# Two mixture layers on one core: biases through the normalised row, fp16 halves for the second products, and a written-out plan that interleaves both layers

## The chip, the cores and the metric

The kernel runs on one core of one Trainium2 chip. The metric is the time of one execution on the device in microseconds (us), as the median of several runs. TensorE is called PE, its weight loads PEld, VectorE DVE, ScalarE ACT, GpSimd POOL; SyncE (SP) issues most of the DMAs.

## What is computed

The input `x` has 128 graphs of 64 nodes with 128 features. Four residual blocks follow each other, each on a layer-normalised `x`:

```python
x = x + gat(layernorm(x), adj, W, a)            # layer 0: attention over a graph's 64 nodes
x = x + moe0(layernorm(x), ...)                 # shared expert 128->512->128, and 2 of 8 experts 128->512->128
x = x + gcn(layernorm(x), adj, W_t, b_t, W_h, theta)   # layer 1: gate*hom + (1-gate)*het, then elu
x = x + moe1(layernorm(x), ...)                 # 2 of 8 experts 128->256->128
# expert: gelu(x @ W1 + b1) @ W2 + b2
```

The two chosen experts of a row in `moe0` are weighted by a softmax over the two largest router logits, in `moe1` they are added unweighted. The expert of a row is known only when its router has run.

## The kernel before, in words

**Blocks.** The 8,192 rows are 16 blocks of 512 rows (4 columns of 128 partitions). Block work "A" is attention and the norm before `moe0`; block work "C" is the layer-1 graph convolution with the norms around it.

**Routing.** Four blocks make a group. When a group's logits are there, DVE picks two experts per row and gives each copy a slot in a list sorted by expert (`top_two`, `give_slots`, `ranks` on PE). POOL then scatters the group's rows to DRAM, one indirect DMA per 128 rows and choice (`scatter`, L580), and later gathers the experts' results back by the same slots (`gather`, L595). That is 2 layers x 64 columns x 2 choices = 256 scatters and 256 gathers. SP brings the sorted rows back transposed, 512 at a time (L489).

**Units and steps.** A unit is 512 sorted rows; each group and layer has 10 units, and each block has one unit "S" for the shared expert. A step of a unit is one 128-wide slice of the hidden layer: 4 steps for S, 4 in layer 0, 2 in layer 1, so 64 + 160 + 80 = 304 steps. In a step PE does the up product in fp16 high and low halves (weights x 256; three matmuls per tile of 128 rows, L1149 to L1151), after one matmul that adds the bias by a 40-row product over 512 columns (L1142); ACT applies gelu (L694, L691 for S) into fp32; PE does the down product in fp32 (L1189, L1176 for S) into `ps_y`, two steps later (`LAG = 2`). The four tiles of a unit may belong to different experts, so the weights of L1149 to L1151 and L1189 are addressed by registers of PE's queue, worked out by instructions there for every step. After a unit ACT copies `ps_y` to `ysb` (L699) and SP stores it, or DVE adds it to `X` (L1032) for S.

**Beats.** Every engine's program is written out by the same generator, `order`. Time is cut into 40 beats of 10 slots. Beat t holds part 0 of block work t, part 1 of t-1, and so on (`PE_AT`, `ACT_AT`, `DVE_AT`, `POOL_AT`, `SP_AT` give each operation's part and slot); first all 16 A, then all 16 C. FFN steps (`units_in`) and POOL's jobs (`jobs_in`) are spread over a beat's slots; which beat holds which of them is a table written by hand. Each engine runs its list strictly in this order and waits on semaphores.

**Weights.** The 13 weight pieces of the first products are staged in `gy`, split by ACT (L632) and DVE (L712) into halves, one piece per beat. The second weights are loaded as fp32.

Of the kernel before, what the change touches and what calls it, by code (L numbers as in the profile page):

```python
# [15 lines left out]
C = 4  # L16
# [11 lines left out]
LAG = 2  # L28
GROUPS = (4, 4, 4, 4)
SLOTS = 10  # L30

# [3 lines left out]
    "A": ({"xa_tr": 2, "scores": 4, "wh": 4}, {"p_tr": 0, "att": 2}, {"logits_0": 1}, {}),  # L35
    "C": ({}, {"adj_tr": 0, "f": 0, "gate": 1, "het": 3, "hom": 3}, {}, {"logits_1": 2}),
}
ACT_AT = {
    "A": ({"xt_a": 2, "wh_copy": 5, "exp_a": 7}, {"pt_copy": 1, "hi_f": 7}, {}, {}),
    "C": ({"hi_b": 4}, {"at_copy": 1, "tanh_b": 2, "het_copy": 4, "exp_b": 7}, {"hi_g": 6}, {}),  # L40
}
DVE_AT = {
    "A": ({"stats_a": 0, "norm_a": 2, "soft_1": 5, "soft_2": 6, "deg": 7, "num": 8},
          {"attend": 3, "stats_f": 4, "norm_f": 6, "low_f": 8}, {"lg_0": 1}, {}),
    "C": ({"comb": 0, "stats_b": 1, "norm_b": 3, "low_b": 4}, {"f_scale": 2, "mix_1": 5, "mix_2": 6},
          {"elu": 1, "stats_g": 2, "norm_g": 5, "low_g": 6}, {"lg_1": 2}),
}
POOL_AT = {
    "A": ({"rstd_a": 1}, {"rstd_f": 5}, {}, {}),
# [3 lines left out]
    "A": ({"adj_next": 9}, {"tr_f": 8}, {}, {}),  # L53
    "C": ({"adj_bd": 0, "tr_b": 5}, {}, {"tr_g": 7}, {}),
}
ROUTE_AT = {"top": 4, "ranks": 7, "slots": 8, "w_tanh": 8}


def mk_adj_ffn_kernel(
# [9 lines left out]
    NG = len(GROUPS)  # L69
    assert gpt == 2 and sum(GROUPS) == NB  # L70

    START = [sum(GROUPS[:g]) for g in range(NG)]
    GROUP_OF = [g for g in range(NG) for _ in range(GROUPS[g])]
    COLS = [C * n for n in GROUPS]
    COLS_MAX = max(COLS)
    UNITS = [-(-(2 * n * P // T + E - 1) // TPU) for n in COLS]
    TILES = [n * TPU for n in UNITS]
    TILES_MAX = max(TILES)
    ROUTES = [(layer, g) for layer in range(2) for g in range(NG)]


    SEQ = [("A", b) for b in range(NB)] + [("C", b) for b in range(NB)]
    BEATS = len(SEQ) + 8
    units_in = [[] for _ in range(BEATS)]
    jobs_in = [[] for _ in range(BEATS)]
    outs_in = [[] for _ in range(BEATS)]
    route_in = [[] for _ in range(BEATS)]

    def spread(items, table, beats):
        for n, item in enumerate(items):  # L90
            table[beats[n * len(beats) // len(items)]].append(item)

    def routed(layer, g):
        return [("F", layer, g, n) for n in range(UNITS[g])]

    def scatters(layer, g):
        return [("scatter", layer, g, j, k) for j in range(COLS[g]) for k in range(2)]

    def gathers(layer, b):
        return [("gather", layer, b, c, k) for c in range(C) for k in range(2)]  # L100

    for b in range(NB):
        units_in[b + 2].append(("S", b))
    for g in range(NG):
        last = START[g] + GROUPS[g] - 1
        route_in[last + 2].append((0, g))
        route_in[NB + last + 3].append((1, g))
        spread(scatters(0, g), jobs_in, list(range(last + 3, last + 6)))
        spread(routed(0, g), units_in, list(range(last + 7, last + 11)))
    for b in range(NB):  # L110
        jobs_in[NB + b - 1].extend(gathers(0, b))
    spread(routed(1, 0), units_in, [26, 27, 28])
    spread(routed(1, 1), units_in, [29, 30, 31])
    spread(routed(1, 2), units_in, [33, 34, 35])
    spread(routed(1, 3), units_in, [37])
    spread(scatters(1, 0), jobs_in, [23, 24, 25])
    spread(scatters(1, 1), jobs_in, [27, 28])
    spread(scatters(1, 2), jobs_in, [31, 32])
    spread(scatters(1, 3), jobs_in, [35])
    for g, beats in enumerate(((29, 30, 31, 32), (33, 34, 36, 36), (36, 36, 36, 36), (38, 38, 38, 38))):  # L120
        for b in range(GROUPS[g]):
            jobs_in[beats[b]].extend(gathers(1, START[g] + b))
            outs_in[min(beats[b] + 1, BEATS - 1)].append(START[g] + b)

    units = [u for t in range(BEATS) for u in units_in[t]]
# [40 lines left out]
    def order(table):  # L166

        for t in range(BEATS):
            items, jobs = slots_of_beat(t)
            for s in range(SLOTS):  # L170
                for part in (3, 2, 1, 0):
                    if 0 <= t - part < len(SEQ):
# [1107 lines left out]
```

## Time and profile before

| | us |
|---|---|
| three runs | 1105.13, 1100.61, 1104.53 (median 1104.53) |
| the profiled execution | 1101.16, of which the span of the profile is 1099.4 |
| busy in it: PE / PEld / DVE / ACT / POOL | 860.9 / 696.5 / 499.8 / 412.1 / 590.8 |
| mean granted TensorE clock | 0.885 of 2.4 GHz |
| indirect DMAs on POOL: scatters, gathers | 256 x 1012 ns, 256 x 972 ns |

All rows are of one profiled execution, in us from the start of its span. A busy time counts an instruction from its start to its end; matmuls overlap each other in the pipeline, so the pitch between starts says what one costs in a row of them. "idle before ... <-X" is the time the engine stood before the instruction, and what ended it.

### The profile page before, as it was taken

How to read it: one execution, taken by the hardware profiler on the slowest of the kernel's cores; microseconds unless marked ns; L12 is line 12 of the kernel's file. 1: busy time of each engine (PE TensorE's matmuls, PEld its weight loads, DVE VectorE, ACT ScalarE, POOL GpSimd, SP SyncE). 2: the span in 40 equal slices, each digit the busy share in tenths (PEclk: the TensorE clock that was granted, in tenths of full speed). 3: DMA queues.
4: the chain of work that ended last, by engine and by line, in shares of the span. 5: the costliest groups of instructions: out<-in, count | busy, mean ns of one | idle time of the engine just before them, and what ended most of it. 6: DMA issues, size and time to landing. Idle time of an engine off the chain costs nothing.

```text
span 1099.4 us, 23443 instructions
## 1 busy us (share of the span) xinstructions
PE 860.9 (78%) x8032; PEld 696.5 (63%) x8032; DVE 499.8 (45%) x1885; ACT 412.1 (37%) x642; POOL 590.8 (54%) x611
## 2 busy tenths in 40 slices
PE   5576786999999999999999998796498716917900
PEld 3465564888888888878777786674376605815800
DVE  5768777434363332744456444473148331301111
ACT  2344444444544443444444454352144312302300
POOL 2012662542234644566634677357663777577775
PEclk9989787999999999999999999798679756967955
DMA  8632423343323335355454454573465325726742
GB/s 234 156 96 49 131 84 79 66 88 74 79 47 70 83 90 104 86 114 114 103 104 86 107 120 94 103 141 99 103 114 131 92 79 107 170 91 130 150 134 71
DMA packets 248751, 114.62 MB, mean 104 GB/s; under 512 B 163450, under 2 KB 239284, under 8 KB 248644
## 3 DMA queue, kind: packets, MB, share of 16 engines
q1 hardware_dynamic: 232260, 79.54, 34.0%
q0 software_dynamic: 16384, 33.59, 11.0%
q8 instruction: 75, 1.23, 0.5%
q14 instruction: 32, 0.26, 0.1%
HBM read 32.33 MB, written 47.19 MB: 72 GB/s over the span
## 4 chain that ended last, share of the span: by engine, by line
PE 54%; POOL 19%; DVE 12%; issue 8%; DMA 5%; ACT 1%; SPq 1%; POOLq 0%; ACTq 0%; DVEq 0%
PE ps_y L1189 15%; POOL gy L595 9%; POOL xs L580 9%; PE ps_h L1149 5%; PE ps_h L1142 5%; PE ps_y L1176 4%; PE ps_h L1151 4%; PE ps_h L1150 4%; DMA xt_f<-xhl 3%; PE ps_s L1046 2%; PE ps_s L1224 2%; PE ps_y L1183 1%; PE ps_s L1078 1%; PE ps_s L1246 1%; PE ps_h L1123 1%
## 5 line engine op out<-in xcount | busy, mean ns | idle before, releaser
L580 POOL DMA_INDIRECT xs<-xhl,slot_u x256 | 259.2, 1012 | 116.7 <-issue 73.4
L595 POOL DMA_INDIRECT gy<-ys,slot_u x256 | 248.8, 972 | 92.0 <-issue 74.3
L694 ACT ACTIVATE h<-ps_h 128x512 f32<-128x512 f32 x240 | 140.7, 596 | 369.0 <-PE ps_h L1151 364.6
L1189 PE MATMUL ps_y<-w2p,h 128*128 x1280 | 177.7, 283 | 0.1
L1142 PE MATMUL ps_h<-is_of,brow 40*128 40x512 f16 x240 | 97.0, 404 | 97.2 <-DMA xs_t<-xs 80.3
L1189 PEld LDWEIGHTS ps_y<-w2p,h 128*128 128x128 f32 x1280 | 155.8, 192 | 6.4 <-issue 0.5
L1149 PE MATMUL ps_h<-xs_t,w1p_h 128*128 128x128 f16 x640 | 118.0, 223 | 0.0
L1150 PE MATMUL ps_h<-xs_t,w1p_h 128*128 128x128 f16 x640 | 116.4, 220 | 0.0
L1151 PE MATMUL ps_h<-xs_t,w1p_l 128*128 128x128 f16 x640 | 116.3, 220 | 0.0
L1142 PEld LDWEIGHTS ps_h<-is_of,brow 40*128 40x128 f16 x240 | 22.4, 93 | 126.1 <-issue 100.2
L1189 PE MATMUL ps_y<-w,h 128*128 x640 | 97.3, 301 | 0.0
L1189 PEld LDWEIGHTS ps_y<-w,h 128*128 128x128 f32 x640 | 84.3, 206 | 4.7 <-issue 1.2
L1149 PEld LDWEIGHTS ps_h<-xs_t,w1p_h 128*128 x640 | 62.5, 98 | 36.6 <-issue 36.6
L1176 PEld LDWEIGHTS ps_y<-w2s,h 128*128 128x128 f32 x512 | 71.8, 209 | 8.0 <-issue 2.2
L1176 PE MATMUL ps_y<-w2s,h 128*128 128x128 f32 x512 | 76.6, 298 | 0.0
L570 POOL TENSOR_TENSOR rs_f<-var_f,neg_half 128x4 f32<-128x4 f32 x16 | 16.8, 1049 | 106.1 <-DVE var_f L748 106.1
L1038 DVE TENSOR_TENSOR X<-X,gy 128x512 f32<-128x512 f32 x16 | 11.1, 693 | 127.2 <-DMA gy<-ys,slot_u 127.2
L1149 PE MATMUL ps_h<-xs_t,w_h 128*128 128x128 f16 x320 | 67.3, 241 | 0.0
L1150 PE MATMUL ps_h<-xs_t,w_h 128*128 128x128 f16 x320 | 66.9, 240 | 0.0
L1151 PE MATMUL ps_h<-xs_t,w_l 128*128 128x128 f16 x320 | 66.8, 239 | 0.0
L691 ACT ACTIVATE h<-ps_h,cols 128x512 f32<-128x512 f32 x64 | 43.9, 686 | 52.3 <-PE ps_h L1125 51.6
L1150 PEld LDWEIGHTS ps_h<-xs_t,w1p_h 128*128 x640 | 63.0, 99 | 0.0
(197 smaller groups left out, 1691.8 us busy)
## 6 DMA issues: line engine op xcount, KB each, us to landing
ys<-ysb SPq DMA_DIRECT2D x80, 256.0 KB
xs<-adj_b SPq DMA_DIRECT2D x2, 2560.0 KB, 16.6
X<-in_x SPq DMA_DIRECT2D x16, 256.0 KB, 3.3
xs<-xhl,slot_u POOLq DMA_INDIRECT x256
gy<-ys,slot_u POOLq DMA_INDIRECT x256
result<-X SPq DMA_DIRECT2D x16, 256.0 KB, 3.4
adj_a<-in_adj SPq DMA_DIRECT2D x16, 128.0 KB, 3.1
gy<-in_L_ffn_W1p SPq DMA_DIRECT2D x8, 256.0 KB, 4.4
```

Source lines behind the costliest of these rows:

```text
L580: pool.indirect_dma_start(xs_d[r % 2], bass.IndirectOffsetOnAxis(ap=slot_u[:, r, k, j:j + 1], axis=0), xhl[:, r % 2, j, :], None).then_inc ...
L595: pool.indirect_dma_start(gy[:, n % 2, k, c, :], None, ys_d[layer, GROUP_OF[b]], bass.IndirectOffsetOnAxis(ap=slot_u[:, r, k, c0 + c:c0 + ...
L691: act.activation(h32[b % 4][:], ps_h[b % 2][:], ACT.Gelu, bias=cols[:, k:k + 1], scale=1.0 / WSCALE).then_inc(gelu, 1)
L694: act.activation(h32[b % 4][:], ps_h[b % 2][:], ACT.Gelu, scale=1.0 / WSCALE).then_inc(gelu, 1)
L1046: ins = pe.transpose(bank[:, c * P:(c + 1) * P], src[:, c * P:(c + 1) * P], ident[:])
L1142: pe.matmul(h[:], brow[:, B1[layer] + k * P:B1[layer] + (k + 1) * P], chosen, start=True, stop=False, skip_group_check=True)
L1149: pe.matmul(h[:, t], wh, xs[:, 0, t], start=False, stop=False, skip_group_check=True)
L1150: pe.matmul(h[:, t], wh, xs[:, 1, t], start=False, stop=False, skip_group_check=True)
L1151: ins = pe.matmul(h[:, t], wl, xs[:, 0, t], start=False, stop=i == TPU - 1, skip_group_check=True)
L1176: ins = pe.matmul(o, h32[q % 4][:, c * P:(c + 1) * P], w2s[:, k, :], start=False, stop=last, skip_group_check=True)
L1189: ins = pe.matmul(o, h32[q % 4][:, c * P:(c + 1) * P], w, start=False, stop=last, skip_group_check=True)
L1224: ins = pe.matmul(s1[:, t], pt_a[:, t], wh_a[:, t], start=True, stop=True)
```

## The change

1. **Biases of the first products.** Of a normalised row the 128 features sum to 0, so the last one follows from the others. The change stores 1.0 in the last feature (the norm writes 127 columns) and replaces each weight matrix by weights relative to its last row, with the bias as the new last row. This is made once on PE: one fp32 matmul with a constant matrix `rel`, and one of a single row for the bias, 14 pieces of 512 columns. The bias matmul L1142 of every step, that of the gate (L1076) and the bias operand of gelu for S go.
2. **Second products in fp16 halves.** gelu is applied twice, into fp32 (`h32`) and into fp16 (`hhi`); DVE subtracts (`hlo = h32 - hhi`); PE does three fp16 matmuls in place of each fp32 one. W2's 13 pieces are split as W1's are. `ps_h` has 3 buffers (before 2), `LAG` is 3.
3. **The plan.** 46 beats. A function `plan()` fills them: at most 16 POOL jobs a beat, routed units until 8 steps are reached (and one S unit from beat 4 to 19), a group's units once its scatters are in an earlier beat, C blocks once gathered. Layer-0 groups are of 3, 4, 5 and 4 blocks. A is spread over four parts rather than three. `xhl` has 10 places of one block; three scatter buffers instead of two.
4. **Smaller things.** Scores s1 + s2 are summed in PSUM by PE; `norm` is applied to the transposed adjacency by four ACT copies, and `f` is copied by ACT instead of DVE (L1008 goes); elu adds min(exp(o), 1) and max(o, 0) to X, and the -1 is added at the end (L845 goes); the separate small PSUM bank goes. Weight pieces are handled four a beat.

```diff
-LAG = 2
-GROUPS = (4, 4, 4, 4)
+LAG = 3
+GROUPS = ((3, 4, 5, 4), (4, 4, 4, 4))
+STEPS_IN_BEAT = 8
+JOBS_IN_BEAT = 16
+PIECES_IN_BEAT = 4
+PLACES = 10
+XS = 3
...
+            if not todo_a or sum(k == "C" for k, _ in held) < 1:
+                gathers("C", 0, todo_c[:2], 2)
+            for n, r in enumerate(ROUTES):
+                while scatters[r] and routed_at[r] < t and len(jobs_in[t]) < JOBS_IN_BEAT:
+                    if n >= XS and done_at.get(ROUTES[n - XS], t) >= t:
+                        break
+                    jobs_in[t].append(scatters[r].pop(0))
+                    scattered_at[r] = t
+            gathers("E", 1, todo_e, 2)
+            steps = 0
+            if shared and part0.get(("A", shared[0]), t) + 4 <= t:
+                units_in[t].append(("S", shared.pop(0)))
+            for l, g in ROUTES:
+                while ffn[l, g] and not scatters[l, g] and scattered_at[l, g] < t and steps < STEPS_IN_BEAT:
+                    units_in[t].append(ffn[l, g].pop(0))
...
+            def weight_rel(n):
...
+                pe.wait_ge(stage_in[n % STAGES], STAGED[n])
+                pe.wait_ge(bias_in[i % LASTS], 16 * (i // LASTS + 1))
...
+                    pe.matmul(o, rel, src, start=True, stop=False)
+                    pe.matmul(o, last_place, bias.rearrange("u (c d) -> u c d", c=C), start=False, stop=True)\
+                      .then_inc(w_rel, 1)
...
                     act.wait_ge(up, b + 1)
+                    need(act, h_low, b - 1)
+                    act.activation(h32[b % 2][:], ps_h[b % 3][:], ACT.Gelu, scale=1.0 / WSCALE)
                     need(act, down, b - 3)
...
+                    act.activation(hhi[b % 4][:], ps_h[b % 3][:], ACT.Gelu, scale=1.0 / WSCALE).then_inc(gelu, 1)
...
+                if name == "low":
+                    dve.wait_ge(gelu, b + 1)
+                    need(dve, down, b - 3)
+                    dve.tensor_tensor(hlo[b % 4][:], h32[b % 2][:], hhi[b % 4][:], ALU.subtract).then_inc(h_low, 1)
...
-                need(pe, gelu, q - 1)
-                h = ps_h[q % 2]
+                need(pe, gelu, q - 2)
+                h = ps_h[q % 3]
...
-                chosen = is_of[0:BR, r, 0, m * TPU:(m + 1) * TPU].unsqueeze(2).to_broadcast([BR, TPU, T])
-                pe.matmul(h[:], brow[:, B1[layer] + k * P:B1[layer] + (k + 1) * P], chosen, start=True, stop=False,
-                          skip_group_check=True)
...
-                pe.wait_ge(gelu, q + 1)
+                pe.wait_ge(h_low, q + 1)
...
+                        e = experts[n][c * P // T]
+                        wh = w2_h[u[1]][:, bass.ds(e, 1), k, :].rearrange("p e d -> p (e d)")
+                        wl = w2_l[u[1]][:, bass.ds(e, 1), k, :].rearrange("p e d -> p (e d)")
+                    pe.matmul(o, hhi[q % 4][:, t], wh, start=False, stop=False, skip_group_check=True)
+                    pe.matmul(o, hlo[q % 4][:, t], wh, start=False, stop=False, skip_group_check=True)
+                    ins = pe.matmul(o, hhi[q % 4][:, t], wl, start=False, stop=last, skip_group_check=True)
```

## Rows read from the trace of the kernel before

**Rows 1.** The page: busy times, and PE, its clock and POOL in 40 slices

```profile
PE 860.9 (78%) x8032; PEld 696.5 (63%) x8032; DVE 499.8 (45%) x1885; ACT 412.1 (37%) x642; POOL 590.8 (54%) x611
...
PE   5576786999999999999999998796498716917900
...
POOL 2012662542234644566634677357663777577775
PEclk9989787999999999999999999798679756967955
```

**Rows 2.** Stretches: us, busy PE, PEld, DVE, ACT, POOL, PEclk, DMA share, GB/s

```profile
0.00:155.00 155.00, 104.96 (x664) 81.94 (x665) 109.25 (x437) 62.03 (x90) 50.01 (x74) 0.90 0.49 131
155.00:425.00 270.00, 258.97 (x2411) 210.84 (x2411) 126.04 (x503) 120.29 (x189) 110.57 (x108) 0.97 0.34 76
425.00:616.00 191.00, 182.65 (x1912) 149.92 (x1911) 97.08 (x371) 84.67 (x135) 105.11 (x103) 0.97 0.47 97
616.00:885.00 269.00, 214.15 (x2093) 173.74 (x2090) 131.39 (x485) 104.93 (x163) 173.68 (x173) 0.86 0.51 112
885.00:1099.00 214.00, 100.12 (x961) 80.07 (x961) 36.09 (x90) 40.16 (x65) 151.43 (x156) 0.71 0.50 117
```

**Rows 3.** Chain that ended last: start, us, what; landmarks of beats and units

```profile
67.78 1.03 DVE xn_f L753 x4
...
84.83 1.03 DVE xn_f L753 x4
...
206.32 1.00 PE ps_s L1212 x8
...
217.38 1.09 PE ps_y L1189 x8
226.01 1.09 PE ps_y L1189 x8
...
272.75 1.00 PE ps_s L1212 x8
...
495.97 1.77 PE ps_s L1246 x8
...
551.91 1.46 PE ps_s L1246 x8
```

**Rows 4.** Groups on POOL from 950 to the end: busy, mean ns, idle before

```profile
L595 POOL DMA_INDIRECT gy<-ys,slot_u x80 | 77.0, 963 | 24.4 <-issue 24.4
L580 POOL DMA_INDIRECT xs<-xhl,slot_u x32 | 31.1, 972 | 18.0 <-issue 9.5 <-PE ps_h L1151 8.5
```

**Rows 5.** PE's timeline through one layer-0 step

```profile
220.44 0.39 PE L1142 MATMUL ps_h<-is_of,brow 40*128 40x512 f16 x1
220.76 0.23 PE L1149 MATMUL ps_h<-xs_t,w1p_h 128*128 128x128 f16 x1
...
221.44 1.11 PE L1189 MATMUL ps_y<-w2p,h 128*128 x8
222.48 0.39 PE L1142 MATMUL ps_h<-is_of,brow 40*128 40x512 f16 x1
```

**Rows 6.** Register instructions of PE's queue (PEldq), lines 1149, 1151, 1189, 511.0 to 513.2

```profile
L1149 PEldq FUSED_REGOPS  x4: 46/48/51, 511.3 to 512.1; - x4
...
L1151 PEldq ALU_OP  x4: 32/32/32, 511.4 to 512.2; - x4
...
L1189 PEldq FUSED_REGOPS  x4: 37/40/42, 512.4 to 512.8; - x4
```

**Rows 7.** Groups on ACT and DVE: busy, mean ns, idle before

```profile
L694 ACT ACTIVATE h<-ps_h 128x512 f32<-128x512 f32 x240 | 140.7, 596 | 369.0 <-PE ps_h L1151 364.6
...
L759 DVE TENSOR_TENSOR xhl_b<-xn_b,xhl_b 128x512 f16<-128x512 f32 x16 | 11.2, 702 | 65.0 <-ACT xhl_b L636 65.0
```

**Rows 8.** Groups on POOL from 616 to 885, with DVE working beside it

```profile
L580 POOL DMA_INDIRECT xs<-xhl,slot_u x78 | 80.8, 1036 | 23.3 <-issue 23.3
L595 POOL DMA_INDIRECT gy<-ys,slot_u x79 | 77.2, 978 | 37.7 <-issue 21.9 <-DVE X L1040 12.9 <-DVE X L819 2.9
```

More of the change, by code:

```diff
@@ L83, in mk_adj_ffn_kernel @@
[L83 to L123, printed above, removed]
+    NG = len(GROUPS[0])
@@ new lines, in mk_adj_ffn_kernel @@
+    assert gpt == 2 and all(sum(sizes) == NB for sizes in GROUPS)
+    ALL = [(layer, g) for layer in range(2) for g in range(len(GROUPS[layer]))]
+    SIZE = {(layer, g): GROUPS[layer][g] for layer, g in ALL}
+    START = {(layer, g): sum(GROUPS[layer][:g]) for layer, g in ALL}
+    GROUP_OF = [[g for g, n in enumerate(sizes) for _ in range(n)] for sizes in GROUPS]
+    COLS = {r: C * SIZE[r] for r in ALL}
+    COLS_MAX = max(COLS.values())
+    UNITS = {r: -(-(2 * COLS[r] * P // T + E - 1) // TPU) for r in ALL}
@@ L125, in mk_adj_ffn_kernel @@
+    PLACE = {}
+    BEATS = plan()
+    prep_in = [list(range(t * PIECES_IN_BEAT, min((t + 1) * PIECES_IN_BEAT, PIECES))) for t in range(BEATS)]
     units = [u for t in range(BEATS) for u in units_in[t]]
@@ L143, in stream @@
             yield q, ("up", q)
+            if q and q - 1 not in flush_after:
+                yield q, ("low", q - 1)
+            if q in flush_after:
+                yield q, ("low", q)
             waiting.append(q)
@@ L169, in order @@
             items, jobs = slots_of_beat(t)
+            for b in outs_in[t]:
+                yield "store", b
             for s in range(SLOTS):
                 for part in (3, 2, 1, 0):
-                    if 0 <= t - part < len(SEQ):
+                    if 0 <= t - part and SEQ[t - part]:
                         kind, b = SEQ[t - part]
@@ L184, in order @@
                     yield item
-            for b in outs_in[t]:
-                yield "store", b
-    BANKS = {"xa_tr": 0, "f": 0, "p_tr": 1, "adj_tr": 1, "scores": 2, "gate": 2}
+    BANKS = {"xa_tr": 0, "wh": 0, "f": 0, "het": 0, "p_tr": 1, "att": 1, "adj_tr": 1, "hom": 1, "scores": 2, "gate": 2,
+             "logits_0": 2, "logits_1": 2, "ranks": 2}
     before_in_bank, latest = {}, {}
@@ new lines, in weight_piece @@
+                i = FIRSTS.index(n)
+                need(sp, w_rel, i - LASTS + 1)
+                if kind == "g":
+                    for k, src in ((THETA, theta), (WH, W_h), (WT, W_t)):
+                        sp.dma_start(stage[:, k], src).then_inc(done, 16)
+                    sp.dma_start(bias_row(n)[:, WT * D:(WT + 1) * D], b_t.rearrange("(u d) -> u d", u=1))\
+                      .then_inc(bias_in[i % LASTS], 16)
+                    return
+                for j in range(loads(n)):
+                    src = W1s if kind == "s" else W1p[e] if kind == "p" else W1[e + j]
+                    k = src.shape[1] // P
+                    sp.dma_start(stage[:, j * k:(j + 1) * k], src.rearrange("d (k p) -> d k p", p=P)).then_inc(done, 16)
@@ L510, in _ @@
                     else:
-                        sp.wait_ge(xs_zero, 1 + 32)
+                        for k in range(XS):
+                            sp.wait_ge(xs_zeroed[k], 16 * 3)
                     for h in range(gpt):
@@ L889, in first_of_equal @@
                                       ALU.is_equal).then_inc(r_top, 1)
-                logits = lg[:, r % 2, 0:n, :]
-                last = START[g] + GROUPS[g] - 1
+                logits = lg[:, layer, 0:n, :]
+                last = START[layer, g] + SIZE[layer, g] - 1
                 dve.wait_ge(small_got, SMALL[f"logits_{layer}", last] + 1)
@@ L1060, in bank_free @@
             def bank_free(name, b):
                 prev = before_in_bank[name, b]
-                if prev:
-                    done = {"xa_tr": a_whs, "f": b_hets, "p_tr": a_x1, "scores": a_s2, "gate": b_tanh}
-                    if prev[0] == "adj_tr":
-                        pe.wait_ge(b_mix, MIX * prev[1] + C)
-                    else:
-                        pe.wait_ge(done[prev[0]], prev[1] + 1)
-            def by_token(bank, b, w, bias=False):
+                if not prev:
+                    return
@@ new lines, in bank_free @@
+                was, n = prev
+                if was in ("logits_0", "logits_1", "ranks"):
+                    pe.wait_ge(small_got, SMALL[prev] + 1)
+                elif was == "hom":
+                    pe.wait_ge(b_mix, MIX * n + C)
+                else:
+                    done = {"xa_tr": a_xt, "wh": a_whs, "f": b_fn, "het": b_hets, "p_tr": a_pt, "att": a_x1,
+                            "adj_tr": b_at, "scores": a_s2, "gate": b_tanh}
+                    pe.wait_ge(done[was], n + 1)
```

691 lines of the change are left out of this document (380 added, 311 removed).

## The prediction

> **What bounds the kernel now.** I read the page first [rows 1]: no engine is busy throughout. PE is at nine tenths or more from about 190 to 600 us and thins out after 700, where POOL rises. The table by stretches [rows 2] says it in numbers, and by the generator's lists the stretches are these: up to 155 beats 0 to 7 (attention alone), to 425 beats 8 to 16, to 616 nearly to beat 24, to 885 beat 32, then the tail. From 155 to 616 PE is busy 96% of the time: PE sets the pace. In the head nothing is full; DVE is the busiest at 109 of 155. After 885 POOL does 151 of 214, and what looks idle on it is mostly the 0.3 us between two indirect DMAs: 80 gathers took 77.0 + 24.4, so 1.27 us each, scatters the same [rows 4]. At that price 512 jobs are 650 us, and the end is POOL's. The chain gives the pitch of beats [rows 3]: 17.1 us in the head (67.78 to 84.83); 66.4 us for two A beats (L1212 at 206.32 and 272.75) that hold 5 routed units, 2 S units and 2 blocks; 55.9 for two C beats with 5 routed units (495.97 to 551.91). A routed unit of layer 0 takes 8.63 (217.38 to 226.01).
>
> **PE, the F steps.** A step is 2.04 us (220.44 to 222.48): 0.32 until the bias matmul is through, 0.68 for 12 fp16 matmuls (0.056 each), 1.04 for 4 fp32 down products [rows 5]. The change takes out the 0.32 and makes the down product 12 fp16 matmuls, 0.67. The array then needs 1.35 a step, 5.7 a unit with the output bias (0.33). But the addresses of the chosen experts' weights come from register instructions in the same queue [rows 6]: 8 for an up product, from 511.3 to 512.2, so 0.12 us each, then 4 for a down, 512.4 to 512.8. These 1.4 us are hidden under 2.04 now. The new down product has a high and a low weight, so 8 of them, and a step has 16 x 0.12 = 1.92; a unit 7.7, with 0.65 for its expert loads, waits and output bias 8.35. What covered them, the bias columns and the slow fp32 passes, is what is removed. Ends: 5.7 if the queue runs ahead under other work, 10.4 if nothing overlaps (4 x (1.92 + 0.67)); I take 8.35, as these instructions now overlap array work without a pause. So a routed unit gains 0.3 us, not 2.9.
>
> **PE, the rest.** Two A beats less 5 units leave 23.2, 11.6 a beat for S and A; S saves 4 x 0.28 in its down products and the scores add 0.2: 10.7. C beats leave 6.4 a beat, less the gate's 4 bias matmuls, an estimate of 0.6 from today's 8.63 unit, which has 4 like them in its last 0.5: 5.8. Two units a beat are 16.7. So an A beat of the new plan (12 steps) is 27.4, a C beat 22.5, with S 27.6. The 28 fp32 matmuls that make the relative weights lie in beats 0 to 3, where PE has room.
>
> **DVE, ACT.** `low` is 304 x 0.69 (nearest row: L759, same shapes and types, 11.2 / 16) = 210 us; the second gelu 304 x 0.596 = 181 [rows 7]. Taken off DVE are L1008 and L845, 18 us together at most, and little else. In A beats DVE is at 126.0 / 9 = 14.0 now [rows 2] and goes to 14.0 + 12 x 0.69 = 22.3; in C beats 97.1 / 6.7 = 14.5 to 19. ACT goes from 13.4 to about 20.5 (24 gelus are 14.3). Both fit under 27.4, neither is free: DVE and ACT now stand in the ring up, gelu, low, down, three steps deep; with `LAG` 3 and three buffers it has some 6 us of slack. The `low` waits for gelu in DVE's list, and norms and attention queue behind it. Four ACT copies for one, between 0.6 (as now) and 4 x 0.6 a block: hidden, ACT has 7 us a beat.
>
> **SP.** Its list gets 14 pieces' bias rows, each waiting for PE to have used the one three before; so the loads of x for blocks 2 and 3 stand behind PE's beat 1. Price between 0 and a beat of 17 us; I take 4, within the head. Zero rows rise from 2 to 3 buffers, in nine parts; they end before the first C. Loading them costs no engine.
>
> **The plan, worked through.** 46 beats. Jobs: none in beats 8, 9, 13, 14 and 23, 8 in 7, 18, 22 and 28, 16 in the others from 6 to 44. When beat 24 starts, 184 jobs are done and 328 to come; the last routed units of layer 1 are in beat 42, and beats 40 to 44 are gathers.
> - Beats 0 to 7: DVE's 109 plus 19 weight pieces and 16 `low` at 0.69, less 1 for two S sums that move out and 4 for the parts that come a beat later: 128. Ends 128 (DVE never waits) and 182 (waits as now, 0.70 busy). I take 152: the logits no longer wait for that block's transpose in the beat before.
> - Beats 8 to 15: 8 x 27.8 = 222, PE-bound with 0.4 for routing.
> - Beats 16 to 23: 27.8, 23 (POOL: 16 x 1.27 + 2.6), 28.2 x 2, 23.5 x 3, 26 = 204; 8 more for three engines above 0.8: 212.
> - From beat 24: 328 x 1.27 = 417, 20 norms' powers at 1.3 = 26, the half empty beat 28 12, last landing and store 6: 461. Today's POOL stands still for another 38 - 22 = 16 us in its 79 gathers from 616 to 885 [rows 8]; I take 16 in all, as there is nearly always another group's job to issue: 477.
>
> Sum 1063, with 1.8 outside the span 1065, against 1101.2 of the profiled execution: 36 less. That execution is 3.4 below the median 1104.5, so 1069, I say 1070.
>
> One rule speaks against it. Scatters last 1036 ns beside a working DVE [rows 8] and 972 in the tail [rows 4]; that is 0.06 on each of 512, and I have counted it inside the 16 us. The Trainium skill (SBUF — State Buffer, "Who interferes with whom") says that a DVE instruction with two SBUF inputs and a GpSimd instruction that reads SBUF exclude each other, and `low` is such an instruction. The trace agrees in sign (1036 against 972); how long one is held off no row shows.
>
> **Rivals.**
> 1. *The ring becomes the bound (slower).* Place: PE's wait for `low` ahead of each down product, in beats 8 to 34. Three engines at 0.8 or more that wait for each other in order do not reach 1.0 of the busiest; today's stretch 616 to 885 shows 214 of 269, 0.80, that of 155 to 425 0.96 [rows 2]. At 0.90, beats 8 to 15 are 30.4 (+21), 16 to 23 15 more, 24 to 34 some 19 more: 1125. It decides once DVE or ACT makes PE wait over 2.5 us a beat. For: DVE's load rises by half. Against: slack of three steps. Also TensorE's granted clock: 0.97 where PE is full, 0.86 at 0.80, 0.71 in the tail [rows 2]; at 1.2 GHz a step is 2.7, no longer hidden under 1.92. It belongs to this case.
> 2. *The register work hides (much faster).* A unit at 6 to 6.5; then DVE's 22.3 and POOL's 22.9 bind: beats 8 to 15 190, 16 to 23 182, the head 140: 1070 - 74 = 996. Against: twelve such instructions already take 1.4 of 2.04.
> 3. *POOL takes it all (no change).* The new plan has nine beats with no or half the jobs; before starts beat 24 near 620 with 211 jobs done, after with 184. If beat 24 comes at 612, 612 + 477 + 5 = 1094 to the profiled run's 1101, 1099 as median.
> 4. *DVE locks POOL out.* If every job that meets a two-input DVE instruction (a third of them at 40% load) is held half of its 0.69: 328 x 0.33 x 0.35 = 38 less the 8 counted: 1100. This is the page's rule above, as it would work here.
>
> **How the numbers follow.** Forecast (1045 to 1095) 0.38, rival 1 0.27, rival 2 0.17, rival 3 0.11, rival 4 0.07. A measurement here can tell 0.5%, 5.5 us. Faster than 1099: the forecast nearly whole, rival 2, a little of 3 and 4: 0.57; within: 0.13; slower than 1110: rival 1 and the edges of 3 and 4: 0.30. The unknown unit (5.7 to 10.4) and the head (128 to 182) reach to both rivals; with a tenth left out on each side the range is 1005 to 1132.
>
> **What would show it.** Right: PE's pitch from step to step near 2.0 with the array idle "issue" between matmuls; `low` at 0.69; beats 8 to 15 near 28; beat 24 near 586; POOL at 1.27 to 1.3 a job and never idle over 2 us from there. Wrong: steps at 1.5; DVE waits for gelu or PE for `low` among the longest waits; POOL waiting for DVE for more than a few us a beat; scatters well over 1036 ns.

## The result, and the profile after

The changed kernel takes 1062.13 us (median of four runs, 1060.59 to 1068.18), the kernel before, run beside it, 1102.57 (1099.9 to 1105.13): a ratio of 0.9644, 95% interval [0.9608, 0.968]. That is 40 us less; forecast were 1070 and 34. All times below are medians in us; those of experiments are given with the ratio to the kernel before that was run beside them, and differences of some 5 us can't be told from none. To compare two experiments of different calls I take the difference of their ratios, times 1102.

The page of the kernel after: busy times, then PE, DVE, POOL and PE's clock in 40 slices, beside [rows 1].

```profile
PE 775.0 (73%) x9002; PEld 628.3 (59%) x9002; DVE 672.1 (63%) x2131; ACT 565.0 (53%) x1021; POOL 632.1 (60%) x616
...
PE   6877669899998987898897887679608968208700
...
DVE  3668988797778876876786656857565555204311
...
POOL 2010471268711687488833878567877777777775
PEclk9968789999999999899899998889768988659955
```

The stretches of [rows 2], for the kernel after (us, then busy PE, PEld, DVE, ACT, POOL, granted clock, DMA share, GB/s):

```profile
0.00:155.00 155.00, 109.75 (x577) 64.23 (x577) 107.58 (x394) 59.38 (x101) 43.61 (x71) 0.83 0.46 129
155.00:425.00 270.00, 246.60 (x3040) 203.90 (x3037) 216.22 (x684) 189.97 (x333) 141.16 (x124) 0.97 0.43 96
425.00:616.00 191.00, 163.17 (x2169) 141.42 (x2170) 139.46 (x448) 124.76 (x237) 120.28 (x108) 0.94 0.53 103
616.00:885.00 269.00, 192.56 (x2458) 167.54 (x2456) 163.97 (x521) 153.94 (x283) 199.39 (x187) 0.85 0.60 126
885.00:1059.00 174.00, 62.95 (x768) 51.18 (x767) 44.83 (x86) 36.97 (x70) 127.65 (x129) 0.68 0.48 112
```

From 155 to 425 three engines are now well filled where before it was PE alone: DVE went from 126 to 216, ACT from 120 to 190, and PE is still at 0.91. POOL's work moved to the front (141 for 111, then 120 for 105 and 199 for 174), and so its tail is shorter: 128 for 151.

The costliest groups of the kernel after, which answer to [rows 7] and [rows 4]:

```profile
L730 POOL DMA_INDIRECT gy<-ys,slot_u x256 | 267.2, 1044 | 128.1 <-issue 73.3
L1140 DVE TENSOR_TENSOR hlo<-h,hhi 128x512 f16<-128x512 f32 x304 | 207.9, 689 | 181.5 <-ACT hhi L826 180.5
L715 POOL DMA_INDIRECT xs<-xhl,slot_u x256 | 271.8, 1062 | 75.7 <-issue 75.2
L824 ACT ACTIVATE h<-ps_h 128x512 f32<-128x512 f32 x304 | 182.7, 601 | 243.5 <-PE ps_h L1271 157.7
L826 ACT ACTIVATE hhi<-ps_h 128x512 f16<-128x512 f32 x304 | 182.6, 601 | 0.0
```

`low` is at 0.689 as forecast, the gelus at 0.601. The indirect DMAs have grown, scatters from 1012 to 1062 ns and gathers from 972 to 1044.

PE's timeline through one layer-0 step of the kernel after, beside [rows 5] (start, duration; the lines left out are the other matmuls of the same two groups of 12):

```profile
232.60 0.23 PE L1269 MATMUL ps_h<-xs_t,w1p_h 128*128 128x128 f16 x1
...
233.49 0.22 PE L1271 MATMUL ps_h<-xs_t,w1p_l 128*128 128x128 f16 x1
233.63 0.22 PE L1308 MATMUL ps_y<-w2p_h,hhi 128*128 x1
233.69 0.22 PE L1309 MATMUL ps_y<-w2p_h,hlo 128*128 x1
233.79 0.22 PE L1310 MATMUL ps_y<-w2p_l,hhi 128*128 x1
...
234.59 0.23 PE L1269 MATMUL ps_h<-xs_t,w1p_h 128*128 128x128 f16 x1
```

The step is 1.99 (232.60 to 234.59), and between matmuls stand gaps of 0.10 to 0.14 wherever a new address is due (233.69 to 233.79, where the pitch would be 0.056). The instructions that make them, in PE's queue, from 233.5 to 235.5:

```profile
L1308 PEldq ALU_OP  x4: 32/32/32, 233.5 to 234.3; - x4
...
L1310 PEldq ALU_OP  x4: 32/32/32, 233.7 to 234.4; - x4
```

Eight in one down product, as the prediction had it. But not every step is like this. From the last tile of one up product to the last tile of the next, the pitches in the pair of units that starts at 249.0 are 1.64, 1.34, 1.34, 2.54, 2.07, 1.95, 1.98 (first at 249.6), and then 12.95 with the attention and S work. What divides them is whose down product stands in the step. With `LAG` 3 a down product comes three steps after its up product, and the steps before this pair were those of a unit S, whose weights need no register. L1308 in the first three pitches, and in the others:

```profile
L1308 PE MATMUL ps_y<-w2s_h,hhi x12: 219/219/219, 249.7 to 253.2; 128*128 128x128 f16 x12
```

```profile
L1308 PE MATMUL ps_y<-w2p_h,hhi x16: 216/216/229, 254.4 to 261.4; 128*128 x16
L1308 PEldq ALU_OP  x14: 32/32/32, 254.3 to 261.3; - x14
```

A step with S's down product has 8 register instructions, those of its up product, and goes at the array's 1.34; one with a routed down product has 16 and takes 1.95 to 2.07 (2.54 across the start of the next unit, with the load of its expert numbers and an output bias). The queue is little ahead of the array: the first register instruction of an up product runs 0.6 to 1.0 us before its matmul in the four fast steps (248.4 for 249.0, 252.4 for 253.4), and 0.1 before it in the others.

Landmarks to whole us, from the timelines: block 8's first transpose of part 0 ("T8", early in beat 8), that of block 15 ("T15", seven beats later), the start of the adjacency's transposes of beats 17 and 24, and the end of the span.

| us | T8 | T15 | pitch of beats 8 to 15 | beat 17 | beat 24 | end | beat 24 to the end |
|---|---|---|---|---|---|---|---|
| after | 166 | 354 | 26.9 | 402 | 567 | 1059 | 492 |
| forecast for it | | | 27.8 | 402 | 586 | 1063 | 477 |

### The profile page after: what moved, and what is told of

It is laid out like the page before. It is cut to its first block, busy times and chain, and to the rows that moved or that the text cites. A ratio compares the mean times of both kernels' runs of the same rounds, so it can differ in the third digit from the quotient of the medians.

```text
span 1059.0 us, 27360 instructions
## 1 busy us (share of the span) xinstructions
PE 775.0 (73%) x9002; PEld 628.3 (59%) x9002; DVE 672.1 (63%) x2131; ACT 565.0 (53%) x1021; POOL 632.1 (60%) x616
## 4 chain that ended last, share of the span: by engine, by line
POOL 40%; PE 22%; issue 16%; DVE 14%; DMA 5%; ACT 3%; SPq 1%; POOLq 0%; DVEq 0%; ACTq 0%
POOL xs L715 19%; POOL gy L730 17%; PE ps_y L1308 3%; PE ps_h L1269 3%; DVE hlo L1140 3%; PE ps_y L1310 2%; PE ps_y L1309 2%; DMA xs_t<-xs 2%; PE ps_h L1271 2%; PE ps_h L1270 2%; PE ps_h L1181 1%; POOL rs_b L705 1%; DMA xs<-xhl,slot_u 1%; PE ps_h L1180 1%; PE ps_s L1153 1%
## 5 line engine op out<-in xcount | busy, mean ns | idle before, releaser
L730 POOL DMA_INDIRECT gy<-ys,slot_u x256 | 267.2, 1044 | 128.1 <-issue 73.3
L1140 DVE TENSOR_TENSOR hlo<-h,hhi 128x512 f16<-128x512 f32 x304 | 207.9, 689 | 181.5 <-ACT hhi L826 180.5
L715 POOL DMA_INDIRECT xs<-xhl,slot_u x256 | 271.8, 1062 | 75.7 <-issue 75.2
L826 ACT ACTIVATE hhi<-ps_h 128x512 f16<-128x512 f32 x304 | 182.6, 601 | 0.0
L1308 PE MATMUL ps_y<-w2p_h,hhi 128*128 x640 | 133.2, 226 | 26.0 <-DVE hlo L1140 25.3
L1309 PE MATMUL ps_y<-w2p_h,hlo 128*128 x640 | 133.4, 226 | 0.0
L1310 PE MATMUL ps_y<-w2p_l,hhi 128*128 x640 | 133.3, 226 | 0.0
L1308 PEld LDWEIGHTS ps_y<-w2p_h,hhi 128*128 128x128 f16 x640 | 64.2, 100 | 43.4 <-issue 29.9
L1269 PEld LDWEIGHTS ps_h<-xs_t,w1p_h 128*128 x640 | 64.5, 101 | 32.4 <-issue 17.1
L1308 PE MATMUL ps_y<-w_h,hhi 128*128 x320 | 67.3, 230 | 14.8 <-DVE hlo L1140 14.6
L1309 PE MATMUL ps_y<-w_h,hlo 128*128 x320 | 67.3, 230 | 0.0
L1310 PE MATMUL ps_y<-w_l,hhi 128*128 x320 | 67.3, 230 | 0.0
```

The source lines that it names most:

```text
L715: pool.indirect_dma_start(xs_d[r % XS], bass.IndirectOffsetOnAxis(ap=slot_u[:, r, k, j:j + 1], axis=0), xhl_of(layer, START[layer, g] + j ...
L730: pool.indirect_dma_start(gy[:, n % 2, k, c, :], None, ys_d[layer, GROUP_OF[layer][b]], bass.IndirectOffsetOnAxis(ap=slot_u[:, r, k, c0 + ...
L826: act.activation(hhi[b % 4][:], ps_h[b % 3][:], ACT.Gelu, scale=1.0 / WSCALE).then_inc(gelu, 1)
L1140: dve.tensor_tensor(hlo[b % 4][:], h32[b % 2][:], hhi[b % 4][:], ALU.subtract).then_inc(h_low, 1)
L1269: pe.matmul(h[:, t], wh, xs[:, 0, t], start=True, stop=False)
L1308: pe.matmul(o, hhi[q % 4][:, t], wh, start=False, stop=False, skip_group_check=True)
```

## The experiments

### Four ways to take or give one part

**e1: the register work away.** The experts of a unit are written as constants, so no weight is addressed by a register and no expert is loaded; PE's matmuls are all there, with other experts' weights than the router chose.

```diff
-                    _, experts[n] = nc.values_load_multi_w_load_instructions(
...
+                    experts[n] = [(m + i) % E for i in range(TPU)]
```

> The changed kernel with the expert of each tile a constant: the loads of the expert numbers and the 16 register instructions of a routed step go. It leaves out the choice of the expert's weights; all matmuls, gelus, subtractions and DMAs stay. Theory (a routed step is bound by register work, 16 x 0.12 = 1.92 us, where it has to run behind itself; the end is POOL's from beat 24): the pitch of steps falls from 1.9-2.0 to 1.35-1.5, beats 8 to 23 lose 1 to 3 us each, what POOL does after them stays; 1015 to 1045 against 1062. Rival (the ring gelu, low, down is the bound, register work hides): pitch and total within 5 us of 1062.

Measured: 1052.74, ratio 0.957 [0.9519, 0.9621]. That is 8 to 9 us less than the changed kernel. Beats 8 to 15 fall from 26.9 to 25.6 each. So the register work is on the path there, but it is far from being what holds the kernel. Much of what it frees turns into waits of PE's down products for `low`: 80.2 us, in the changed kernel 42.6.

```profile
PE ps_y L1306 <- DVE hlo L1140: 80.2, 34, 7.2
```

**e2: the second products back in fp32.** The whole of part 2 of the change is undone (W2 in fp32, one gelu, no `low`, one fp32 matmul per tile, which waits for gelu), while `LAG` 3 and three `ps_h` buffers stay.

```diff
-                    pe.matmul(o, hhi[q % 4][:, t], wh, start=False, stop=False, skip_group_check=True)
-                    pe.matmul(o, hlo[q % 4][:, t], wh, start=False, stop=False, skip_group_check=True)
-                    ins = pe.matmul(o, hhi[q % 4][:, t], wl, start=False, stop=last, skip_group_check=True)
+                    ins = pe.matmul(o, h32[q % 4][:, t], wh, start=False, stop=last, skip_group_check=True)
```

> The changed kernel with its second products as before: one gelu into fp32, no subtraction on DVE, four fp32 matmuls per step, W2 in fp32 (scaled by 256). Plan, biases and all else stay. Theory (register-bound): a step is now 0.68 + 1.04 = 1.72 us of array over 12 x 0.12 = 1.44 of register work, less than the 1.92 of the changed kernel, and DVE is rid of 208 us and ACT of 183; so 1035 to 1062, the fp16 second products gave nothing here. Rival (the fp16 second products are what gained): 1075 or more, since 4 fp32 matmuls cost 1.04 us and 12 fp16 ones 0.67, 0.37 x 304 = 112 us of array.

Measured: 1003.03 (1001.98 to 1003.72), ratio 0.9106 [0.9063, 0.9149]. **It beats both kernels**: 9% under the one before, 59 us under the change. The busy line of its page, and two of the stretches:

```profile
PE 770.4 (77%) x7786; PEld 669.7 (67%) x7786; DVE 479.1 (48%) x1827; ACT 422.7 (42%) x717; POOL 592.4 (59%) x616
```

```profile
155.00:425.00 270.00, 259.65 (x2725) 233.26 (x2723) 148.98 (x577) 136.76 (x220) 132.85 (x128) 0.99 0.45 99
425.00:616.00 191.00, 170.13 (x2023) 159.98 (x2021) 101.48 (x401) 100.98 (x182) 127.31 (x125) 0.95 0.50 112
```

PE is busy as long as in the changed kernel (770 for 775), at a higher share of the time (260 of 270): the fp16 halves took nothing off PE's busy time, and DVE was given 193 us and ACT 142.

**e3: `low` short.** DVE subtracts 16 of the 512 columns; the rest of the low half stays zero. Every wait is kept.

```diff
-                    dve.tensor_tensor(hlo[b % 4][:], h32[b % 2][:], hhi[b % 4][:], ALU.subtract).then_inc(h_low, 1)
+                    dve.tensor_tensor(hlo[b % 4][:, 0:16], h32[b % 2][:, 0:16], hhi[b % 4][:, 0:16],
+                                      ALU.subtract).then_inc(h_low, 1)
```

> The changed kernel with the subtraction `low` on 16 of 512 columns (the rest of hlo stays 0, so most of the low half of h is left out); every wait and matmul stays. DVE loses some 304 x 0.5 = 150 us. Theory (DVE is no bound, its waits cost little): 0 to 15 us less than 1062. Rival (the ring through DVE is the bound): 25 us less or more.

Measured: 1022.55, ratio 0.9283 [0.9237, 0.9329]: 40 us less, from an operation that is 176 ns instead of 689, with its place in the ring unchanged. That is two thirds of what e2 wins. It is not all DVE's time: POOL's indirect DMAs fall too, to 1002 and 995 ns, and the next section takes that apart.

**e4: the bias matmul back.** The 512-column matmul ahead of each routed up product returns, with a zero weight.

```diff
+                pe.matmul(h[:], pr_a[0:BR, 0, nodes:2 * nodes].bitcast(F16), chosen, start=True, stop=False,
+                          skip_group_check=True)
```

> The changed kernel with a 40-row matmul over 512 columns put back ahead of each routed up product (with zero weights, so it adds nothing): 240 x 0.32 = 77 us of array time. Theory (these columns hide under register work): 0 to 15 us more than 1062. Rival (array time counts, as it did before the change): 40 to 77 us more.

Measured: 1073.39, ratio 0.9741 [0.9692, 0.979]: 11 us more, for 77 us of columns by the price of the expectation. By the pitches the matmul takes 0.42 of the array and not 0.32 (steps with S's down product go from 1.34 to 1.76), 240 x 0.42 = 101 us. Most of it disappears under the register work: steps with a routed down product took 1.95 to 2.07 and now take 1.76 to 2.03.

### What `low` costs: its ring, its port, its gelu

**e6: `low` reads PSUM.** One of its two inputs comes from PSUM, so only one comes from SBUF; its duration is the same, 687 ns for 689. PE must then wait for the `low` of three steps before, ahead of the up product that overwrites that PSUM buffer. (`low` takes the value before gelu, so the low half is another number.)

```diff
-                    dve.tensor_tensor(hlo[b % 4][:], h32[b % 2][:], hhi[b % 4][:], ALU.subtract).then_inc(h_low, 1)
+                    dve.tensor_tensor(hlo[b % 4][:], ps_h[b % 3][:], hhi[b % 4][:], ALU.subtract).then_inc(h_low, 1)
...
+                need(pe, h_low, q - 2)
```

> The changed kernel with `low` reading PSUM (the up product) and hhi instead of h32 and hhi: same shape and length on DVE, but one SBUF input instead of two; PE's up product also waits for the low three steps back. The values of hlo are not the low half of h. Theory A (DVE instructions with two SBUF inputs hold up POOL's indirect DMAs): scatters and gathers fall from 1062 and 1044 ns to about 1000 and 990, as in the kernel with the short low, and the time by 15 to 35 us to 1027-1047. Theory B (what hurts is DVE's time in the ring): the jobs may change, the total stays within 8 us of 1062 or rises.

Measured: 1054.57, ratio 0.9573 [0.9537, 0.9608]. POOL's and DVE's groups of e6:

```profile
L715 POOL DMA_INDIRECT xs<-xhl,slot_u x256 | 257.0, 1004 | 76.4 <-issue 75.5 <-DVE slot_u L1057 0.8
L730 POOL DMA_INDIRECT gy<-ys,slot_u x256 | 252.6, 987 | 132.5 <-issue 73.2 <-DMA ys<-ysb 42.2 <-DVE X L939 15.6
L1140 DVE TENSOR_TENSOR hlo<-ps_h,hhi 128x512 f16<-128x512 f32 x304 | 207.3, 687 | 204.2 <-ACT hhi L826 199.9 <-issue 3.8
```

DVE does the same 207 us of `low`, yet the indirect DMAs are back at 1004 and 987 ns, where they are in e2 (1003 and 987), which has no `low` at all. So it is not that DVE is busy: it is the second SBUF input. Few of the DMAs are hit, and those hard; the same lines with shortest, median and longest duration, first the changed kernel, then e6:

```profile
L715 POOL DMA_INDIRECT xs<-xhl,slot_u x256: 954/970/2627, 124.5 to 946.5; - x128
L730 POOL DMA_INDIRECT gy<-ys,slot_u x256: 940/955/2632, 270.6 to 1051.2; - x128
```

```profile
L715 POOL DMA_INDIRECT xs<-xhl,slot_u x256: 954/969/1709, 127.3 to 942.8; - x128
L730 POOL DMA_INDIRECT gy<-ys,slot_u x256: 940/951/1487, 277.8 to 1045.1; - x128
```

The groups of the first fence from beat 24 to the end, first the changed kernel, then e6:

```profile
L730 POOL DMA_INDIRECT gy<-ys,slot_u x200 | 206.0, 1030 | 98.6 <-issue 57.8 <-DMA ys<-ysb 38.0 <-DVE X L939 1.7
L715 POOL DMA_INDIRECT xs<-xhl,slot_u x128 | 132.8, 1038 | 38.2 <-issue 37.7 <-PE ps_h L1271 0.3 <-DMA ys<-ysb 0.2
```

```profile
L730 POOL DMA_INDIRECT gy<-ys,slot_u x200 | 197.4, 987 | 100.1 <-issue 58.1 <-DMA ys<-ysb 38.4 <-DVE X L939 2.1
L715 POOL DMA_INDIRECT xs<-xhl,slot_u x128 | 128.2, 1002 | 38.9 <-issue 38.1 <-DVE slot_u L1057 0.8
```

That is 8.6 + 4.6 = 13.2 us less of POOL's time, and this stretch is 479 us long in e6 (574 to 1053), 492 in the changed kernel: the same 13. Before it e6 is the slower one, with PE's added wait: beat 24 starts at 574 for 567. Net are 6 in the profiled spans, 8 by the ratios. The Trainium skill (SBUF — State Buffer, "Who interferes with whom") says that a DVE instruction contends with a GpSimd one that reads SBUF when it has two SBUF inputs, and not when it has at most one and runs in no 2-port mode. The traces agree with both halves. By them the size is 0.06 us per indirect DMA on average, 256 x (58 + 57) ns = 29 us in all.

**e7: the second gelu short.** ACT's fp32 gelu is done on 16 columns; the high half is whole, the low half wrong elsewhere.

```diff
-                    act.activation(h32[b % 2][:], ps_h[b % 3][:], ACT.Gelu, scale=1.0 / WSCALE)
+                    act.activation(h32[b % 2][:, 0:16], ps_h[b % 3][:, 0:16], ACT.Gelu, scale=1.0 / WSCALE)
```

> The changed kernel with the fp32 gelu on 16 of 512 columns (h32 stays 0 elsewhere, so the low half of h is wrong in value, not in cost); ACT loses about 304 x 0.39 = 120 us, DVE and PE do what they did. Theory A (port and DVE's occupancy are the cost): 0 to 10 us less than 1062. Theory B (the length of the ring up, gelu, gelu, low, down is the cost): 20 to 40 us less.

Measured: 1061.98, ratio 0.9628 [0.9596, 0.9659]. No difference, with 118 us less on ACT (447.2 for 565.0 busy). With the full gelu the ring is longer by 0.42 us per step (601 for 185 ns), and that costs nothing that can be measured.

Where the ring does hurt is where DVE does something long ahead of `low`. DVE and ACT of the changed kernel at the end of a routing:

```profile
211.66 0.17 DVE L1035 TENSOR_SCALAR cnt_i<-ps_s 128x8 int32<-128x8 f32 x1 [1.09 <-PE ps_s L1231]
...
216.03 0.17 DVE L1070 TENSOR_SCALAR w_r<-th_r 128x16 f32<-128x16 f32 x1
216.10 0.68 DVE L1140 TENSOR_TENSOR hlo<-h,hhi 128x512 f16<-128x512 f32 x1
```

```profile
216.88 0.60 ACT L824 ACTIVATE h<-ps_h 128x512 f32<-128x512 f32 x1 [2.39 <-DVE hlo L1140]
```

For 4.4 us DVE works through `slots`; the `low` queued behind it comes late, and ACT waits 2.39 us for its `h32` buffer. PE has attention and S work here and doesn't stand. Ten us before, behind `top_two`, it does: `hhi` is written by 201.8, `low` starts only at 204.23, and PE has waited 2.60 us for it.

```profile
204.23 0.68 DVE L1140 TENSOR_TENSOR hlo<-h,hhi 128x512 f16<-128x512 f32 x1
```

```profile
205.04 0.22 PE L1308 MATMUL ps_y<-w2p_h,hhi 128*128 x1 [2.60 <-DVE hlo L1140]
```

Over the whole span ACT waits 48.6 us for `low` and PE's down products 42.6, by the table of waits:

```profile
ACT h L824 <- DVE hlo L1140: 48.6, 39, 7.9
...
PE ps_y L1308 <- DVE hlo L1140: 42.6, 19, 5.3
```

Where each experiment wins is seen in the lengths of the stretches between the landmarks (us, profiled executions):

| us | to T8 | T8 to T15 | to beat 17 | to beat 24 | to the end |
|---|---|---|---|---|---|
| after | 166 | 188 | 48 | 165 | 492 |
| e1, no registers | 167 | 179 | 45 | 167 | 490 |
| e3, short `low` | 165 | 184 | 45 | 154 | 473 |
| e6, `low` from PSUM | 169 | 195 | 50 | 160 | 479 |
| e2, fp32 | 162 | 181 | 44 | 150 | 463 |

In beats 8 to 15 the register work is the larger limit (e1 wins 9, e3 4), as the prediction had it. From beat 17 on it is `low`: e1 wins nothing more, e3 11 and 19. Of the 19, POOL's indirect DMAs make up 12 (338.8 to 326.9 us) and its powers for the norms 2 (23.0 to 20.9), the effect that e6 shows by itself. The other 24 of e3's 38 (1059 to 1021) are left for DVE's time in its list; no run gives them alone, but a ring shorter by ACT's 0.42 us wins nothing (e7). The granted clock moves along: between beats 17 and 24 it is 0.93 in the changed kernel, 0.98 in e3 and 0.90 in e1. How much of a difference is its doing no run separates, nor whether it matters to the clock that PE multiplies mostly zeros in e3.

### The plan by itself, and other sizes of it

**e8: no part 1 in the steps, no part 2.** e2 with the bias matmul of e4: the plan, `LAG` 3 and the smaller things remain, each routed step costs PE what it cost before (2.04).

> The kernel with fp32 second products (1003 us) with the 512-column matmul put back ahead of each routed up product (zero weights): the plan and the smaller things remain of the change. Steps are array-bound there (0.68 + 1.04 against 1.44 of register work), so the 0.32 counts where PE sets the pace: 1018 to 1045. If it hides there too, under 1010. Either way the distance to before, 1103, is what the plan is worth: 60 us or more.

Measured: 1046.91, ratio 0.9525 [0.9466, 0.9584], PE busy 850.7. The plan and what goes with it are worth 52 to 56 us. With e4 this closes a square:

| us | bias matmul there | bias matmul gone |
|---|---|---|
| second products fp32 | e8 1046.91 | e2 1003.03 |
| second products in fp16 halves | e4 1073.39 | after 1062.13 |

By the ratios, taking the bias columns out is worth 46 us with fp32 down products, 11 with fp16 ones. The fp16 halves cost 24 us with the bias matmul there, 59 without it. The pitches of routed layer-0 steps in the same kernels, in the pairs of units from 215 to 290 us and without the first step of a unit:

| pitch, us | with S's down product | with a routed down product |
|---|---|---|
| e8: bias, fp32 | 2.04 | 2.04 |
| e2: fp32 | 1.62 | 1.62 |
| e4: bias, halves | 1.76 | 1.76 to 2.03 |
| after: halves | 1.34 | 1.95 to 2.07 |
| e10: as after, no registers | 1.34 | 1.34 to 1.62 |

On the array the bias matmul is 0.42 a step (2.04 to 1.62, 1.76 to 1.34) and the fp16 halves save 0.28 (2.04 to 1.76, 1.62 to 1.34). In e2 all of a step's 12 register instructions hide, and a routed step is faster than one of the changed kernel.

**e9: bigger beats, on e2.** 20 jobs and 12 routed steps a beat, 43 beats.

```diff
-STEPS_IN_BEAT = 8
-JOBS_IN_BEAT = 16
+STEPS_IN_BEAT = 12
+JOBS_IN_BEAT = 20
```

> The kernel with fp32 second products and a plan of up to 12 routed steps and 20 POOL jobs a beat (43 beats, fewer beats without jobs) instead of 8 and 16. Theory (the end is POOL's sum of jobs and of the beats in which it has none): three beats fewer, 980 to 1000 against 1003. Rival (PE is the bound up to beat 24, uneven beats only add waits): 1003 to 1025.

Measured: 1069.15, ratio 0.9708 [0.9671, 0.9745], 66 us more than e2. Any thought that fewer beats save time falls. Two more runs took the numbers apart.

**e11: 20 jobs, 8 steps; e12: 16 jobs, 12 steps**, both on e2, both 45 beats.

> e2 (the changed kernel with second products in fp32, 1003) with 20 POOL jobs a beat and 8 steps as now (45 beats for 46). e9 had 20 jobs and 12 steps and cost 66 us. Theory S (it was the 12 steps: three routed units beside an S unit in one beat and none in the next, with PE stalled in one and POOL in the other): this stays within 15 of 1003. Theory J (it was the 20 jobs: a beat of 20 is 25 us of POOL, over what its other engines take, and the next beat's block is late): this costs 25 us or more, 1030 to 1060.

> e2 with 12 routed steps a beat and 16 jobs as now (45 beats for 46): A beats of 16, 16, 12, 4 and 4 steps in place of 12 each. Theory S: the long beats hold PE 33 us and more while POOL stands, and the empty ones hold POOL: 40 us or more over 1003. Theory J: within 20 of 1003.

Measured: e11 1019.08, ratio 0.9249 [0.9217, 0.9281], 16 us over e2; e12 1047.95, ratio 0.9514 [0.9464, 0.9564], 45 over. The sum, 61, is near e9's 66. The 12 steps do the most, as theory S had it; e11 is at the edge of what S allows, so the jobs cost something too. In e12 beats 8 to 15 take (372 - 170) / 7 = 28.9 us each for e2's 25.9, and POOL's slices of e12, then of e2, show what uneven beats do:

```profile
POOL 2011470046830276827747367777877776777775
```

```profile
POOL 2011372157530577658753777577777777777775
```

Where the seventh to ninth slice of e2 hold 2, 1 and 5, those of e12 hold 0, 0 and 4. By both plans beats 8, 9, 13 and 14 have no job for POOL; in e12 each of them has three routed units instead of two, so POOL stands longer, and other beats have none.

### Whether the register work is the next limit

**e10: e3 and e1 together.** `low` on 16 columns, the experts as constants.

> The changed kernel with both e3's short low (16 of 512 columns) and e1's experts written as constants, so no register instruction addresses a weight. In the changed kernel the register work was worth 9 us while DVE carried the whole low. Theory D (a step has two limits, DVE's ring at 2.0 us and the register work just under it, each hiding the other): with low short, taking the register work away is worth more than 9: 1022.5 less 20 to 30, so 993 to 1003, with the pitch of up products nearer the array's 1.35 us. Rival R (the register work runs ahead under other work in both, and was never near the limit): the two add up, 1022.5 - 9 = 1013, within 4.

Measured: 1005.18, ratio 0.9132 [0.9102, 0.9161]. Against e3 that is 17 us less, between the 9 of the rival and the 20 of theory D; neither holds as put. The register work costs twice as much once DVE is relieved. In beats 8 to 15 the two are clearly not additive: 26.9 after, 26.3 with short `low`, 25.6 without registers, 23.7 with both, that is 0.6, 1.3 and 3.2 less. The pitches of a pair of layer-0 units are then 1.64, 1.34, 1.34, 1.82, 1.34, 1.57, 1.34. The stretch from T8 to T15 (162 to 328):

```profile
162.00:328.00 166.00, 158.75 (x2214) 138.14 (x2212) 109.55 (x482) 129.78 (x234) 70.82 (x68) 1.00 0.47 104
```

The same stretch of the changed kernel (166 to 354):

```profile
166.00:354.00 188.00, 177.10 (x2216) 148.08 (x2214) 151.15 (x480) 132.82 (x233) 78.85 (x67) 0.97 0.41 92
```

With the registers and most of `low` away the fp16 kernel arrives where e2 stands with its whole work done, 1005 to 1003. So even then the fp16 halves gain nothing here.

**e5: the kernel before with constant experts.**

> The kernel before with the experts written as constants: no register work, the array's work as it was. My prediction said that the 1.4 us of register work a step are hidden under 2.04 us of array work. Theory: then this is 1100, within 5. Rival: the register work was on the path already in the kernel before (a wait for h to be addressed after each expert load), and this saves 20 us or more, 1080.

Measured: 1101.34, ratio 0.9998 [0.9968, 1.0029]. The 1.4 us of register work a step were hidden under 2.04 us of array work, as the prediction said. They still are in e2, under 1.62; what uncovers the register work is the halves, which shorten the array's part to 1.34 and raise the instructions from 12 to 16.

## Why the prediction was right, and where it wasn't

**The total** is 8 us off, and part of that is luck. Two errors of opposite sign are in the span: beat 24 came 19 early, what follows it took 15 more. The 4 that are left of them, and some 4 more in the step from one profiled execution to a median (forecast 1063 to 1070, measured 1059.0 to 1062.13), make the 8.

**PE, the F steps.** The rates were right: a down product in fp16 halves has eight register instructions, and a step with sixteen takes 1.95 to 2.07 (forecast 1.92 and some more). The unit of 8.35 was too long, because not each step has sixteen. With `LAG` 3 the down products in the first three steps of a beat's pair of units are those of the S unit, and the pair's own last three fall among attention and S work, where their register instructions are covered. The seven pitches of a beat with two units are 12.9, so a unit is some 7.4, and "a routed unit gains 0.3 us, not 2.9" became 1.2. The end "5.7 if the queue runs ahead under other work" is not what happened: the queue is ahead by some 1 us at the end of the other work, and the fast steps are fast because they have half the register instructions. The two terms of the array's saving were off in opposite directions, 0.42 for the bias and 0.28 for the halves where 0.32 and 0.37 stood; their sum, 0.70 for 0.69, was right.

**What failed is the reading "PE's registers are what holds a routed step, DVE and ACT fit under it".** It holds in beats 8 to 15, where e1 wins 9 us and e3 4, and there DVE's load was well forecast (151 us of 188, 21.6 a beat for 22.3). Over the whole kernel e1 puts the register work at 8 to 9 us, e3 DVE's `low` at 40. The prediction had its order at nothing; what I hadn't priced is `low` behind a norm or a routing in one strict list, and most of that falls after beat 17. **Rival 1** (the ring) is thus present in kind, with the 43 us of PE's and 49 of ACT's waits shown above, though not as 1125 and not at the 2.5 us a beat that it asked for: in beats 8 to 15 PE waits 6.4 us for `low`, 0.9 a beat. The plan's gain outweighs it. Of the prediction's own signs of being wrong two came: DVE's wait for `hhi` is the longest of the table of waits (180.5 us), and scatters take 1062 ns; nor is POOL free of waits over 2 us after beat 24 (38.0 us in two, for `ys`).

**PE, the rest.** Beats 8 to 15 are 26.9, forecast 27.8: units shorter by 1.9 a beat, the rest longer by 1 (12 for 10.7 and the 0.4 for routing). Beat 17 started at 402, forecast 152 + 222 + 27.8 = 402. That the two meet is luck of some 6 us: T8 (166) is in slot 3 of the 10 of beat 8, so by the pitch this beat starts near 158, an estimate, for 152 forecast, and the nine beats from there took 244 for 250.

**Beats 17 to 23** took 165, forecast 212 - 27.8 = 184, and this is the 19. Eight of them were set aside for "three engines above 0.8" and weren't needed. Ten of the other 11 lie in beats 17 and 18, 41 us (402 to 443) for forecast 51: beat 17 has no block of its own and was priced at 23 by POOL's 16 jobs. Beats 19 to 23 took 124 for 125, in spite of the shorter unit.

**From beat 24.** 492, forecast 477. POOL's groups above give 339 + 96 = 435 us for 328 jobs, 1.33 each, and not 1.27 (417); the norms 23 (forecast 26); the remaining 34 are waits and the last landing (forecast 12 + 6 + 16, of which 8 were meant for contention). The term for contention is mis-sized: e6 shows 13 us of it on the end alone, and I had 8. Even without it a job is 1.29 there (e6: 325.6 + 96.2 for 328), and not 1.27.

**Rival 2** (register work hides, 996) named a unit at 6 and beats of 23.8. e10 shows that state, 23.7 and 1005, but only with the register work and `low` both cut: taking the registers alone doesn't get there. **Rival 3** (POOL takes it all) falls: the plan by itself is worth over 50 us (e8), in spite of nine beats with half the jobs or none. That gain was never worked out by itself; it stood inside the sum over beats. **Rival 4** (DVE locks POOL out) is right in mechanism: 29 us of POOL's time, of which 13 fall where POOL sets the end, not 38. Most jobs go as fast as without `low` (median 970 and 955 ns for 969 and 951), where it had a third of them held.

**ACT.** The second gelu at nothing: right (e7). **Biases:** the bias matmul "covers" register work: right with the halves, and seen directly in 11 us for 101 of columns (e4). With fp32 down products its columns count nearly half, 46 us.

**Left open.** e2 is 59 under the changed kernel, e3 40. From beat 24 on e2 takes 463, the changed kernel 492; POOL's instructions make up 16 of these 29 us (361.8 to 345.8 by the same groups), 13 are longer waits, whose single causes stay open. How much of part 4's smaller things is in the 52 to 56 us of e8, no run tells.

## What to carry to other kernels

An edit that shortens one engine's work per step is worth what the next limit leaves of it: list per step the array work, the instructions that the engine's own queue needs for addresses, and the work added to others, and see which is longest after the edit. Splitting an operand into halves to save matmul passes pays only if somebody idle makes the halves; here DVE's subtraction sat in one ordered list with norms and routing, and cost more than PE gained. When a change has several parts, run the kernel without each part: the one that looked like its core was a loss of 59 us inside a gain of 40.

## What the runs showed of the hardware

- A DVE instruction with two SBUF inputs lengthens indirect DMAs on POOL; one with an input in PSUM, as long and as frequent, doesn't: means of 1062 and 1044 ns against 1004 and 987. It hits few of them: the medians are 970 and 955 against 969 and 951, the longest 2627 and 2632 against 1709 and 1487. POOL's power for `rs_g` is hit too, 1251 ns against 1044.
- A register instruction in PE's queue takes 32 to 46 ns by its record in the changed kernel, but where sixteen stand in a step the gap it leaves between matmuls is 0.10 to 0.14 us. Beside 24 fp16 matmuls that take 1.34 us, eight of them hide and sixteen don't (1.95 to 2.07); beside 12 fp16 and four fp32 ones, 1.62 us, twelve hide.
- On the array three fp16 passes for each fp32 one save 0.28 us for four tiles of 128 rows (1.62 to 1.34 a step), and with register addressing not even that. A 40-row matmul of 512 columns ahead of them takes 0.42.
